# Two-part output of a mixture-of-experts stage: copying the sums before the last nine tiles, and scattering those tiles into the output

### What does this kernel compute?

```python
gates = jax.nn.softmax(x @ Wg + bg, axis=-1)            # 8 experts
_, top_idx = jax.lax.top_k(gates, 2)                    # 2 of them for each token
mask = jax.nn.one_hot(top_idx, E).sum(axis=-2)
g = gates * mask
g = g / jnp.maximum(jnp.sum(jnp.abs(g), axis=-1, keepdims=True), EPS)
h = jnp.einsum('btd,edh->bteh', x, W1) + b1             # 256 -> 1024
h = jax.nn.gelu(h, approximate=False)
eo = jnp.einsum('bteh,ehd->bted', h, W2) + b2           # 1024 -> 256
out = residual + jnp.einsum('bte,bted->btd', g, eo)     # x is layernorm(residual)
```

### What was edited?

The tiles fall into three sections with a table each: 16 early ones, 14 in the middle, which take the partly filled tiles, and 9 last ones that are certainly full. After the scatter of tile 29 SyncE copies `sum_dram` to the output; GpSimd waits for the copies ahead of scatter 30, and the tiles 30 to 38 are added straight into the output. The scaled result gets a second buffer, and the wait for the scatter before moves from VectorE to GpSimd. VectorE computes the two late tables at the place of the one.

```diff
-LATE = TILES - EARLY
+LAST = -(-(SLOTS - E * (P - 1)) // P) - EARLY
+MID = TILES - EARLY - LAST
+TABLE = max(EARLY, MID, LAST)
...
-        yout = fold[:, 3 * D:4 * D]
+        yout = [fold[:, 3 * D:4 * D], sel[:, 0:D]]
...
-            with sp.Fori(EARLY // 2, TILES // 2) as t:
+            with sp.Fori(EARLY // 2, (EARLY + MID) // 2 + 2) as t:
+                for u in range(2):
+                    next_records(2 * t + (u + 1))
+                    load_w1(2 * t + u, u)
+            out_v = out.rearrange("b p d -> (b p) d")
+            rows_ = N_TOK // 4
+            sp.wait_ge(y_scat, 16 * (EARLY + MID))
+            for i in range(4):
+                sp.dma_start(out_v[i * rows_:(i + 1) * rows_, :],
+                             sum_dram.ap()[i * rows_:(i + 1) * rows_, :]).then_inc(fin_out, 16)
+            with sp.Fori((EARLY + MID) // 2 + 2, TILES // 2) as t:
                 for u in range(2):
                     next_records(2 * t + (u + 1))
                     load_w1(2 * t + u, u)
             load_w1(TILES - 1, 0)
+            sp.wait_ge(fin_out, 16 * 4)
             sp.wait_ge(y_scat, 16 * TILES)
-            out_v = out.rearrange("b p d -> (b p) d")
-            rows_ = N_TOK // 4
-            for i in range(4):
-                sp.dma_start(out_v[i * rows_:(i + 1) * rows_, :],
-                             sum_dram.ap()[i * rows_:(i + 1) * rows_, :]).then_inc(fin_out, 16)
-            sp.wait_ge(fin_out, 16 * 4)
...
             def scatter(j):
 
                 pool.wait_ge(y_sb, j + 2)
+                if j > 0:
+                    pool.wait_ge(y_scat, 16 * j)
+                if j == EARLY + MID:
+                    pool.wait_ge(fin_out, 16 * 4)
                 own_wait(pool)
                 pool.indirect_dma_start(
-                    out=sum_dram.ap()[0:EARLY_B * S if j < EARLY else N_TOK + P, :],
+                    out=sum_dram.ap()[0:EARLY_B * S if j < EARLY else N_TOK + P, :] if j < EARLY + MID
+                    else out.rearrange("b p d -> (b p) d"),
                     out_offset=bass.IndirectOffsetOnAxis(ap=row_no[:, j * META + 2:j * META + 3], axis=0),
-                    in_=yout, in_offset=None, compute_op=ALU.add).then_inc(y_scat, 16)
+                    in_=yout[j % 2], in_offset=None, compute_op=ALU.add).then_inc(y_scat, 16)
...
+            def late_tables():
+
+                tile_counts(c_t[:, :], 0)
+                then(dve.tensor_tensor(c_t[:, :], c_t[:, :], taken[:, 0:E], ALU.subtract))
+                tile_ends(c_t[:, :])
+                tiles_taken(c_last, c_t[:, :], LAST)
+                then(dve.tensor_tensor(taken_too[:, 0:E], taken[:, 0:E], c_last, ALU.add))
+                tile_counts(c_all, P - 1)
+                then(dve.tensor_tensor(c_all, c_all, taken_too[:, 0:E], ALU.subtract))
+                tile_table(EARLY, MID, c_all, taken_too)
+                tile_table(EARLY + MID, LAST, c_last, taken)
+                dve.sem_inc(tables_ok, 1)
...
-            def result(j, e):
+            def result(j, u, e):
                 dve.wait_ge(y_ps, j + 2)
                 dve.wait_ge(y_sb, j + 1)
                 dve.tensor_tensor(ysum, psVO[:, 0:D], relb[:, bass.ds(e * D, D)], ALU.add).then_inc(y_step, 1)
                 dve.wait_ge(y_step, j + 2)
-                if not (isinstance(j, int) and j == 0):
-                    dve.wait_ge(y_scat, 16 * j)
-                dve.tensor_scalar(yout, ysum, metas[:, bass.ds(j * META + 1, 1)], None, ALU.mult) \
+                if not (isinstance(j, int) and j <= 1):
+                    dve.wait_ge(y_scat, 16 * (j - 1))
+                dve.tensor_scalar(yout[u], ysum, metas[:, bass.ds(j * META + 1, 1)], None, ALU.mult) \
                     .then_inc(y_sb, 1)
...
-            result(5, expert(5))
-            tile_table(EARLY, LATE, P - 1, True)
+            result(5, 1, expert(5))
+            late_tables()
             dve.wait_ge(tables_ok, 2)
             xs_evac(8)
```

More of the change, by code:

```diff
@@ L167, in vit_layer_kernel @@
         row_no = metas.bitcast(I32)
[L168 to L172, removed]
+        at = 1280
+        c_ge, c_gt = (fold[0:1, at + i * TABLE * E:at + (i + 1) * TABLE * E] for i in range(2))
+        at += 2 * TABLE * E
+        c_w, incl = (fold[0:1, at + i * E * E:at + (i + 1) * E * E] for i in range(2))
+        at += 2 * E * E
+        c_e, c_off, c_in, tile_no = (fold[0:1, at + i * TABLE:at + (i + 1) * TABLE] for i in range(4))
+        at += 4 * TABLE
+        c_step, c_room, c_all, c_last, taken_step = (fold[0:1, at + i * E:at + (i + 1) * E] for i in range(5))
+        at += 5 * E
+        taken, taken_too = (fold[0:1, at + i * (E + 1):at + (i + 1) * (E + 1)] for i in range(2))
         psS = [ps("psS0"), ps("psS1")]
@@ L460, in _ @@
             pool.wait_ge(xpart_ok, 3)
-            pool.iota(tile_no, pattern=[[1, LATE]], base=0, channel_multiplier=0,
+            pool.iota(tile_no, pattern=[[1, TABLE]], base=0, channel_multiplier=0,
                       allow_small_or_imprecise_dtypes=True).then_inc(gp_late, 1)
@@ L464, in _ @@
             pool.memset(taken, 0.0).then_inc(gp_late, 1)
-            pool.wait_ge(gp_late, 3)
+            pool.memset(taken_too, 0.0).then_inc(gp_late, 1)
+            pool.wait_ge(gp_late, 4)
             pool.affine_select(out=incl, in_=incl, compare_op=ALU.is_ge, fill=0.0, base=0,
@@ L1259, in _, with tile_counts, tile_ends, tile_table @@
             te_ = lambda t, a, b: t[:, 0:a * b].rearrange("p (a b) -> p a b", a=a, b=b)
-            def tile_table(at, tiles, rounding, late):
+            def tile_counts(dst, rounding):
                 then(dve.tensor_scalar(c_i[:, :], counts[0:1, 0:E], float(rounding), None, ALU.add))
                 then(dve.tensor_scalar(c_i[:, :], c_i[:, :], 7, None, ALU.arith_shift_right))
[L1265 to L1269, removed]
-                then(dve.tensor_reduce(c_end[:, :], te_(c_w, E, E), AX.X, ALU.add))
-                if late:
+                then(dve.tensor_tensor(dst, c_i[:, :], e_tiles[:, :], ALU.subtract))
+            def tile_ends(src):
+                then(dve.tensor_tensor(te_(c_w, E, E), te_(incl, E, E), under(src, E), ALU.mult))
+                then(dve.tensor_reduce(c_end[:, :], te_(c_w, E, E), AX.X, ALU.add))
+            def tile_table(at, tiles, src, first=None):
+                tile_ends(src)
+                then(dve.tensor_scalar(c_step[:, :], src, -1.0, float(ROW_TILES), ALU.mult, ALU.add))
+                if first is not None:
+                    then(dve.tensor_tensor(taken_step[:, :], first[:, 1:E + 1], first[:, 0:E], ALU.subtract))
                     then(dve.tensor_tensor(c_step[:, :], c_step[:, :], taken_step[:, :], ALU.add))
@@ L1280, in tile_table, with tiles_taken, early_tables @@
                 then(dve.tensor_tensor(c_in[:, 0:tiles], tile_no[:, 0:tiles], c_off[:, 0:tiles], ALU.add))
-                if late:
-                    then(dve.tensor_scalar(c_in[:, 0:tiles], c_in[:, 0:tiles], taken[:, 0:1], float(E * ROW_TILES),
+                if first is not None:
+                    then(dve.tensor_scalar(c_in[:, 0:tiles], c_in[:, 0:tiles], first[:, 0:1], float(E * ROW_TILES),
                                            ALU.add, ALU.min))
[L1284 to L1292, removed]
+                then(dve.tensor_scalar(tile_row[:, at:at + tiles], c_in[:, 0:tiles], float(P), None, ALU.mult))
+            def tiles_taken(dst, src, tiles):
+                then(dve.tensor_tensor(c_room[:, :], src, c_end[:, :], ALU.subtract))
+                then(dve.tensor_scalar(c_room[:, :], c_room[:, :], float(tiles), 0.0, ALU.add, ALU.max))
+                then(dve.tensor_tensor(dst, c_room[:, :], src, ALU.min))
+            def early_tables():
+                tile_counts(c_t[:, :], 0)
+                tile_table(0, EARLY, c_t[:, :])
+                dve.sem_inc(tables_ok, 1)
+            def late_tables():
+                tile_counts(c_t[:, :], 0)
+                then(dve.tensor_tensor(c_t[:, :], c_t[:, :], taken[:, 0:E], ALU.subtract))
[6 more added lines that the diff above has]
+                tile_table(EARLY + MID, LAST, c_last, taken)
+                dve.sem_inc(tables_ok, 1)
             for g in range(B // NG - 2):
@@ L1298, in _ @@
             step(B - 1, 1, nxt=False, done=(B - 4, 0), place=g)
-            dve.wait_ge(gp_late, 4)
-            tile_table(0, EARLY, 0, False)
+            dve.wait_ge(gp_late, 5)
+            early_tables()
             step(B, 0, front=False, nxt=False, done=(B - 3, 1))
-            tiles_taken()
+            tiles_taken(taken[:, 0:E], c_t[:, :], EARLY)
             def xs_evac(j):
@@ L1332, in _ @@
             xs_evac(2)
-            result(0, expert(0))
+            result(0, 0, expert(0))
             xs_evac(3)
-            result(1, expert(1))
+            result(1, 1, expert(1))
             xs_evac(4)
-            result(2, expert(2))
+            result(2, 0, expert(2))
             keep_logits(B - 1)
@@ L1343, in _ @@
             masks(B // NG - 1)
```

(15 more changed lines are left out.)

### Where does the old version spend its time?

One profiled execution on the slowest core, in us unless ns is written; L12 is line 12 of the kernel. 1 busy time (PEld: TensorE's weight loads), 2 busy tenths in 40 slices (PEclk: granted clock), 3 DMA queues, 4 the chain that ended last, 5 costly groups with the idle time before them and its releaser, 6 DMA issues.

```text
span 610.3 us, 12723 instructions
## 1 busy us (share of the span) xinstructions
PE 519.1 (85%) x3490; PEld 423.8 (69%) x3491; DVE 249.8 (41%) x1076; ACT 271.3 (44%) x1003; POOL 224.0 (37%) x198
## 2 busy tenths in 40 slices
PE   2326888999978998896689999999999999999990
PEld 1214555666655665563589999899999999999870
DVE  1568677777855785664322231111111111111110
ACT  1012876887765876675323432333322222333310
POOL 2379102223344334435123345433333333333321
PEclk9667999999988998899699999999999999999996
DMA  7942001120203020304656666666666666666714
GB/s 248 326 144 69 2 19 60 46 86 19 88 19 88 17 86 18 87 18 111 230 172 173 175 173 173 172 172 175 182 179 194 191 193 177 173 172 173 179 19 147
DMA packets 50853, 78.51 MB, mean 129 GB/s; under 512 B 10384, under 2 KB 39328, under 8 KB 50624
## 3 DMA queue, kind: packets, MB, share of 16 engines
q1 hardware_dynamic: 39104, 66.28, 33.3%
q0 software_dynamic: 8592, 10.58, 10.5%
q10 hardware_dynamic: 3120, 1.23, 0.8%
HBM read 68.27 MB, written 11.90 MB: 131 GB/s over the span
## 4 chain that ended last, share of the span: by engine, by line
PE 45%; issue 24%; POOL 12%; DMA 8%; DVE 3%; ACT 2%; another core or an unknown queue 1%; ACTq 1%; SPq 1%; POOLq 0%; DVEq 0%
PE psVO L954 19%; PE psS L942 10%; PE psP L942 9%; POOL fold L446 5%; DMA fold<-xn_dram,sel 4%; POOL kbd L256 3%; POOL rstd L404 2%; DMA xw<-in_x 2%; POOL meta_dram L413 2%; PE psQK L930 1%; PE psQK L773 1%; ACT prob L590 1%; PE psP L806 1%; DMA sel<-meta_dram 1%
## 5 line engine op out<-in xcount | busy, mean ns | idle before, releaser
L954 PE MATMUL psVO<-xw,prob 128*128 x624 | 141.8, 380 | 0.8 <-DVE fold L1313 0.8
L954 PEld LDWEIGHTS psVO<-xw,prob 128*128 128x128 f32 x624 | 115.5, 190 | 15.8 <-issue 1.2
L491 POOL DMA_INDIRECT sum_dram<-fold,sel x39 | 62.1, 1592 | 167.9 <-DMA sel<-meta_dram 123.0
L590 ACT ACTIVATE prob<-prob,smin 128x128 f32<-128x128 f32 x256 | 99.5, 394 | 12.0 <-DVE smin L1094 10.3
L678 ACT ACTIVATE prob<-psS,b1T 128x128 f32<-128x128 f32 x160 | 45.6, 369 | 99.7 <-PE psS L942 94.7
L404 POOL TENSOR_TENSOR rstd<-ve,minus_half 128x1 f32<-128x1 f32 x32 | 28.1, 880 | 148.2 <-DVE ve L1055 148.2
L678 ACT ACTIVATE prob<-psP,b1T 128x128 f32<-128x128 f32 x152 | 43.3, 373 | 85.6 <-PE psP L942 81.8
L942 PEld LDWEIGHTS psS<-fold,w1c 128*128 128x128 f32 x640 | 77.2, 198 | 1.9 <-DVE fold L1308 1.0
L942 PE MATMUL psS<-fold,w1c 128*128 128x128 f32 x640 | 77.8, 282 | 0.6 <-DVE fold L1308 0.6
L796 PE MATMUL psS<-kbd,qkT 128*128 128x512 f32 x128 | 70.5, 636 | 5.2 <-DVE smin L1094 4.6
L942 PEld LDWEIGHTS psP<-fold,w1c 128*128 128x128 f32 x608 | 70.7, 192 | 3.0 <-DVE fold L1308 2.1
(11 more groups left out here) (161 smaller groups left out, 569.5 us busy)
## 6 DMA issues: line engine op xcount, KB each, us to landing
w1c<-in_L_ffn_W SPq DMA_DIRECT2D x39, 1024.0 KB
xw<-in_x SPq DMA_DIRECT2D x16, 512.0 KB, 9.3
xw<-in_L_ffn_W SPq DMA_DIRECT2D x8, 1024.0 KB
sum_dram<-h_all SPq DMA_DIRECT2D x17, 128.0 KB
xn_dram<-xn SPq DMA_DIRECT2D x16, 128.0 KB
out<-sum_dram SPq DMA_DIRECT2D x4, 512.0 KB, 5.7
kbd<-rel_dram ACTq DMA_DIRECT2D x4, 256.0 KB, 9.2
relb<-in_L_ffn_b SPq DMA_DIRECT2D x1, 1024.0 KB, 4.8
```

The costliest lines, as they stand in the source:

```text
L491: pool.indirect_dma_start(out=sum_dram.ap()[0:EARLY_B * S if j < EARLY else N_TOK + P, :], out_offset=bass.IndirectOffsetOnAxis(ap=row_no[ ...
L590: i = act.activation(blk, blk, ACT.Exp, bias=smin[:, k:k + 1], scale=-1.0, accum_out=ssum[:, k:k + 1])
L954: i = pe.matmul(psVO[:, 0:D], hT[u][:, c * P:(c + 1) * P], xw2[:, bass.ds(e * (HC * D) + c * D, D)], start=(c == 0), stop=(c == HC - 1))
```

### How fast was the old version?

| what | value |
|---|---|
| median of 3 runs (lowest, highest) | 610.57 us (608.66, 614.52) |
| profiled execution: time, span | 612.33 us, 610.3 us |
| TensorE busy, 520 to 560 us | 40.0 of 40 us, granted clock 1.00 |
| VectorE, ScalarE, GpSimd busy, same stretch | 6.45, 12.58, 14.43 us |
| share of the DMA engines, same stretch | 0.66 |
| granted clock, 288 to 292 and 296 to 304 us (before the first tiles) | 0.65 and 0.50 |
| gather of the last tile, issue to landing, by the chain of waits | 7.61 us |
| output copies | 4 of 512 KB, median 5.7 us from issue to landing |

### What was predicted before the run?

TensorE was taken to bound the expert stage, at about 7.24 us a tile. 610.6 - 10.1 (end and second buffer) + 6 (gather 34) + 2.7 (tables) = 609.2 us; predicted 609.0 us, range 603.5 to 614.5 us.

### Faster or slower?

Slower: a run takes 1.4% more time than it did.

| kernel | median (lowest to highest) | ratio, 95% interval |
|---|---|---|
| before, 10 runs | 610.57 us (608.66 to 614.52) | 1 |
| changed, 10 runs | 619.12 us (617.00 to 624.17) | 1.0137, 1.0102 to 1.0172 |

The change made the kernel 1.4% slower. The span of the profiled execution went from 610.3 to 618.1 us. Up to tile 7 the two traces lie within 0.4 us of each other; behind it three stretches differ.

The account below looks back on a forecast made before the run.

Parts of the forecast that it names:

- Step: without the copies at the end, the program ends when the last scatter lands, 9.7 us earlier: At the end of the kernel: with the copies gone, the program ends with the last scatter's landing, 9.7 us less.
- Step: the copies hold back gather 34, and TensorE waits about 5 us and loses perhaps 1 us of clock: Ahead of scatter 30: gather 34 starts near 549 us instead of 542.49 us, costing TensorE 6 us with the clock.
- the forecast's split into gathers beside a weight load and gathers without one: At gather 34: a gather takes up to 7.6 us beside a weight load, some 4 us without.
- Step: the longer tables cost 2.7 us at tile 8: At tile 8: about 22 more small VectorE steps, 4.6 us; 1.95 us of slack hide part, 2.7 us remain.
- Step: the second result buffer saves about 0.4 us: At the end: the last scaling no longer waits for the scatter before, about 0.4 us saved.
- The way that was named for a slower kernel: Copies under the weight loads end near 552 us; TensorE waits 10 us, then half clock: 617.2 us; slower over 1%: 0.08.

### Why was the prediction wrong?

The prediction was 609.0 us, no change; the kernel took 619.12 us instead of 610.57 us. The main cause: GpSimd must wait for the four copies ahead of scatter 30, and gather 34 stands behind that scatter in its program, so TensorE stops 6.3 us for the rows of tile 34 and then runs about 1.6 us longer at half clock. With the gathers issued one place ahead, and the copies and the wait left as they are, the kernel took 610.56 us, 1.22 us more than the kernel before in the same comparison (609.34 us) instead of 8.55 us more: 7.3 us of the changed kernel's time hang on that order.

1. *Step: without the copies at the end, the program ends when the last scatter lands, 9.7 us earlier.* This is the step that failed most. The last scatter of the changed kernel has landed by 613.5 us, but the span is 618.1 us: GpSimd's program closes with a drain of 8.71 us from the issue of the last scatter. It was in the trace before, from 596.7 us, hidden behind the copies. The kernel before with its copies left out took 606.30 us instead of 610.67 us, and its drain ended at 602.8 us in a span of 603.0 us. So the removal is worth 4.4 us by the times and 4.7 us by the trace of the changed kernel; 5 us of the forecast gain did not exist.

2. *Step: the copies hold back gather 34, and TensorE waits about 5 us and loses perhaps 1 us of clock.* The mechanism was right: it waited 6.27 us, and sixteen products took 5.21 us instead of 3.62 us. The sizes were somewhat low, 7.9 us instead of 6 us. Counted from the issue of scatter 29, gather 34 was issued 16.1 us later (554.62 - 538.54), where the forecast had 15.7 us; but it took 6.2 us to land instead of about 5 us (the trace before has landings of gathers from 4.11 to 7.61 us, and the 4.11 us one also had a weight load issued 1.3 us ahead of it, so that the forecast's split into gathers beside a weight load and gathers without one has no support there), and the clock took 1.6 us instead of 1 us. The copies themselves were hardly slowed by the weight loads beside them: 9.4 us from the first issue to the last landing (542.44 to 551.84 us), against 9.2 us until SyncE went on at the end of the kernel before (600.65 to 609.9 us).

3. *Step: the longer tables cost 2.7 us at tile 8.* The wait was 2.84 us. That the size of the wait came out is in part luck: the tables grew by 24 steps (from 16 to 40), not by about 22, and 22 steps of 0.2 us are 4.4 us and not the 4.6 us that were put down; measured, the 24 steps took 4.6 us (8.4 instead of 3.8 us). Left out was the clock: the 32 products behind the wait took 5.46 us instead of 3.73 us, at a mean granted clock of 0.66 from 366 to 371 us, which makes it 4.6 us. With only the tables changed and the output path of before, the kernel took 616.22 us instead of 610.67 us. With the gathers one place ahead, moving the second table behind tile 8's rows took the time from 610.56 to 606.37 us, 4.2 us.

4. *Step: the second result buffer saves about 0.4 us.* From the start of the last products to the issue of the last scatter it was 5.97 us (596.90 - 590.93) and became 5.50 us (609.37 - 603.87). Right.

The sum of the sizes in the trace: the last scatter is issued 12.5 us later (609.37 - 596.90), and the end behind it is 4.7 us shorter; 7.8 us remain, the difference of the two spans. The times differ by 8.55 us. The forecast had -10.1 + 6 + 2.7; the traces show -5.2 (the end and the second buffer) + 7.9 + 4.6 = 7.3 us, and 0.5 us of smaller differences along the way, which no run assigns. The way that was named for a slower kernel (copies that end 5 us later than forecast, 617.2 us) is not what happened: from the landing of scatter 29 the copies took 9.4 us, where 9.8 us were forecast; they ended at 551.84 us because the whole kernel ran 5.2 us later by then. The time lies above the forecast mostly because the gain at the end was half of what was forecast, and for the rest because each of the two stops cost 1.9 us more.

The clock's part in both stops is what the Trainium skill describes on the page "TensorE: Matmul & The Clock Gate", section "What's actually happening": TensorE falls to 1.2 GHz when it is idle and goes back to 2.4 GHz once it is busy. The trace agrees: the granted clock was 1.00 from 548 to 554 us, when TensorE was busy, 0.50 from 560 to 564 us, behind the stop of 6.27 us, and 1.00 again from 568 us. At a stop of 2.8 us the fall is not certain: four kernels had 5.46 us of products behind the wait at tile 8, but with the gathers one place ahead, the profiled execution had the same 2.85 us wait at tile 8, and the products behind it took 3.83 us.

What stays open: why 5.5 us were lost with the tables alone, and 4.2 us when the second table was moved. The trace with the tables alone has the same wait of 2.85 us and the same 5.46 us behind it: from the turning of tile 8's rows to that of tile 9's it is 12.0 us instead of 7.6 us, 4.4 us more. From there to the turning of tile 38's rows it loses another 1.7 us against the kernel before (214.2 instead of 212.5 us) in small delays. The kernel before without its copies, in which nothing differs on that stretch, loses 0.7 us there against the same trace, so a part of it differs from execution to execution; whether the tables cause the rest, no run shows.

### What carries over to other kernels?

Before work at the end is taken away, look at which other engine or queue would end last without it: closing instructions that nobody sees behind a longer tail, as GpSimd's drain here, set what can be gained. When an engine that issues both prefetches and results gets a new wait, put the prefetches ahead of it in program order and keep their lead for every later one; moving only the next two passed the same stop on. Price a stop of TensorE by the rows behind it too, since the products after it may run at half clock.

### What did the runs show of the hardware that was not expected?

GpSimd's drain at the end of a program whose last instruction is an indirect DMA lasted 8.71 us in each of the seven traces (before, changed, and five of the experiments) where it followed the issue directly, and 6.93 us where GpSimd first waited for the landing; that wait made the kernel 4.4 us slower (623.49 against 619.12 us). The drains of the other engines were, in all eight traces, from 7 ns (SyncE) to 2.84 us (the queue of weight loads). On the page "VectorE: DVE Perf Modes", section "The DRAIN you can't avoid", the Trainium skill puts the drains of the preamble and postamble, which the runtime adds, at about 12 ns on all five engines. SyncE's 7 ns is of that size; GpSimd's 8.71 us is not. The drains measured here stand under the kernel's own closing line, so the two need not be of one kind; for what ends this kernel, the measured 8.71 us decides.
